# Attention's first five product groups placed ahead of the first layer's last transposes in TensorE's order

**Profile.** How to read it: one execution, slowest core, us unless ns; L and a number is a source line. 1 busy time by engine, 2 the same in 40 slices (tenths; PEclk the granted TensorE clock), 3 DMA queues, 4 the chain that set the end, 5 groups by cost and what they waited for, 6 DMA issues and landing times. The chain is left out here.

```text
span 1524.4 us, 28562 instructions
## 1 busy us (share of the span) xinstructions
PE 1450.3 (95%) x10037; PEld 1275.5 (84%) x10037; DVE 1002.2 (66%) x2354; ACT 845.0 (55%) x1983; POOL 568.9 (37%) x587
## 2 busy tenths in 40 slices
PE   5999997999999999999999999999998988999977
PEld 4899986898998998998999999999996866777755
DVE  4577864787687786786787777776775693222226
ACT  5788874665565565565565565565554222454335
POOL 2122320332232332332333233233234436777753
PEclk8999998999999999999999999999999799999999
DMA  3010100000000000000000000000001823333336
GB/s 115 7 37 2 43 9 22 8 15 8 8 15 8 8 15 8 8 15 8 8 17 5 8 22 1 8 22 1 5 1 59 207 49 111 102 104 104 101 123 237
DMA packets 47817, 63.02 MB, mean 41 GB/s; under 512 B 13232, under 2 KB 34560, under 8 KB 47552
## 3 DMA queue, kind: packets, MB, share of 16 engines
q1 hardware_dynamic: 40096, 40.49, 8.6%
q0 software_dynamic: 7584, 20.72, 4.4%
HBM read 44.54 MB, written 16.65 MB: 40 GB/s over the span
## 5 line engine op out<-in xcount | busy, mean ns | idle before, releaser
L1146 POOL TENSOR_TENSOR a_prob<-a_prob,a_inv 128x256 f32<-128x256 f32 (+6 forms) x224 | 282.9, 1269 | 563.0 <-DVE a_inv L1120 562.7
L1038 ACT ACTIVATE a_pthi<-psum 128x512 fp32r<-128x512 f32 (+3 forms) x384 | 180.1, 491 | 204.0 <-PE psum L1002 203.8
L1084 DVE TENSOR_TENSOR a_ptlo<-psum,a_pthi 128x512 fp32r<-128x512 f32 (+3 forms) x384 | 203.9, 549 | 51.9 <-ACT a_pthi L1038 50.9
L1065 ACT ACTIVATE a_prob<-psum,a_nmx 128x256 f32<-128x256 f32 (+6 forms) x224 | 178.1, 796 | 54.3 <-DVE a_nmx L1115 32.7
L1115 DVE TENSOR_REDUCE a_nmx<-psum 128x1 f32<-128x1024 f32 (+7 forms) x256 | 191.0, 752 | 9.0 <-ACT a_prob L1065 0.5
L1002 PE MATMUL psum<-ident,a_prob 128*128 128x128 f32 x1120 | 153.7, 274 | 3.0 <-ACT a_prob L1065 2.4
L1002 PEld LDWEIGHTS psum<-ident,a_prob 128*128 128x128 f32 x1120 | 129.5, 141 | 11.2 <-ACT a_prob L1065 3.0
L42 PE MATMUL psum<-a_qkhi 128*128 128x512 f32 (+4 forms) x384 | 137.6, 358 | 0.0
L44 PE MATMUL psum<-a_pthi,a_vlo 128*128 128x512 f32 (+3 forms) x384 | 132.6, 345 | 0.0
L43 PE MATMUL psum<-a_ptlo,a_vhi 128*128 128x512 f32 (+3 forms) x384 | 132.5, 345 | 0.0
L42 PE MATMUL psum<-a_pthi,a_vhi 128*128 128x512 f32 (+3 forms) x384 | 132.4, 345 | 0.0
(11 more groups left out here) (334 smaller groups left out, 4029.7 us busy)
## 6 DMA issues: line engine op xcount, KB each, us to landing
e_wr<-picked_rows SPq DMA_DIRECT2D x16, 512.0 KB, 9.6
e_wr<-in_moe_w SPq DMA_DIRECT2D x8, 512.0 KB, 6.0
g_xf<-in_xT SPq DMA_DIRECT2D x8, 256.0 KB, 3.8
x<-g_x SPq DMA_DIRECT2D x8, 256.0 KB, 2.1
aw_in<-in_aw_v SPq DMA_DIRECT2D x8, 256.0 KB, 2.8
aw_in<-in_aw_q SPq DMA_DIRECT2D x8, 256.0 KB, 2.7
aw_in<-in_aw_k SPq DMA_DIRECT2D x8, 256.0 KB, 2.8
aw_in<-in_aw_o SPq DMA_DIRECT2D x8, 256.0 KB, 2.8
```

Source lines behind the costliest of these rows:

```text
L1038: return nc.scalar.activation(out, of, ACT.Copy, scale=scale)
L1065: return nc.scalar.activation(probs(s)[:, 0:(t + 1) * P], scores(u, t), ACT.Exp, bias=stat(nmx, u, t), accum_out=stat(tot, u, t))
L1084: return nc.vector.tensor_tensor(out, of, hi.bitcast(F32), ALU.subtract)
L1146: nc.gpsimd.tensor_tensor(x, x, stat(inv, u, t).broadcast_to([P, (t + 1) * P]), ALU.mult).then_inc(pool_s, 1)
```

**Starting point.**

| what | value |
|---|---|
| time, median of 3 runs | 1523.68 us (1522.68 to 1524.38) |
| profiled execution: time, span | 1526.22 us, 1524.4 us |
| TensorE busy | 1450.3 us, 95% of the span |
| VectorE, ScalarE, GpSimd busy | 1002.2, 845.0, 568.9 us |
| 240 to 246 us: TensorE busy, granted clock | 3.36 of 6.00 us, 1.00 |
| 246 to 252 us | 0.12 of 6.00 us, 0.62 |
| 252 to 258 us | 3.88 of 6.00 us, 0.50 |
| 258 to 266 us | 8.00 of 8.00 us, 0.80 |
| 266 to 280 us | 13.96 of 14.00 us, 1.00 |
| one q, k or v group: ScalarE copy, VectorE subtraction | 0.60 us, 0.69 us |

**Reference program.**

```python
x = x + layernorm(first_layer(layernorm(x)))        # end of the first layer
x = rmsnorm(layernorm(x), ln1_w)                    # xx, transposed: input of attention
q = x @ q_w.T ; k = x @ k_w.T ; v = x @ v_w.T       # 16 heads of 128
p = softmax(causal(q @ k.T * scale)) ; o = p @ v    # per head
hid = y + o @ o_w.T                                 # then the experts
```

**Patch.** The five groups, in the order q, k (first 512 tokens), v, q, k (second 512), are issued by TensorE inside the first layer's block, between the transposes of unit 6 and those of unit 7. Each waits for the units that it reads and for the last first-layer reader of its PSUM bank; attention's TensorE list begins after them. Its step counter is made early, so that both blocks count on it. The other engines' lists stay as they were.

```diff
@@ -35,6 +35,7 @@
 HEADS = 16
 QHD = 192
 AW_AT = 210912
+FIRST_PRODUCTS = ((("qk", 0, 0), 6), (("qk", 0, 1), 4), (("v", 0, 0), 0), (("qk", 0, 2), 1), (("qk", 0, 3), 5))
 
 
 def product3(nc, out, w, x, first, last):
@@ -452,8 +453,33 @@
                 after(pe, (u, "hx1", "hx0"), *emptied("NX", u))
                 return turn("NX", hx)
 
+            def first_product_of_attention(n, k):
+                units = ((0, 2), (4, 6))[n[2] // 2] if n[0] == "qk" else (2 * n[2],)
+                after(pe, *((u, "xh0", "xh1", "xl0", "xl1") for u in units))
+                _, b, u = TURNS[k][-1]
+                after(pe, (u, *EMPTIED[b]))
+                xx, w_hi, w_lo = (keep["xx_hi"], keep["xx_lo"]), keep["aw_hi"], keep["aw_lo"]
+                for c in range(DC):
+                    if n[0] == "qk":
+                        _, head, part = n
+                        kind, g = "qk"[part % 2], part // 2
+                        cols = [x[:, c, :].rearrange("p (j b t) -> p j b t", j=4, b=2)[:, 2 * g:2 * g + 2, 0, :] for x in xx]
+                        last = product3(nc, psum[:, k, :], [w[kind][:, c, head * P:head * P + P] for w in (w_hi, w_lo)], cols,
+                                        c == 0, c == 1)
+                if n[0] == "v":
+                    for i in range(2):
+                        for c in range(DC):
+                            tile = [x[:, c, n[2] * 512 + i * P:n[2] * 512 + i * P + P] for x in xx]
+                            last = product3(nc, psum[:, k, i * 256:i * 256 + 256], tile, (w_hi["v"][:, c, :], w_lo["v"][:, c, :]),
+                                            c == 0, c == 1)
+                last.then_inc(keep["attn_tensor_steps"], 1)
+
             gate_weights()
             for n, u in ORDER["pe"]:
+                if (n, u) == ("nxT", NU - 1):
+                    pe.wait_ge(s_aw, 3)
+                    for first, k in FIRST_PRODUCTS:
+                        first_product_of_attention(first, k)
                 work(n, u).then_inc(pe_s, 1)
 
         @block.scalar
@@ -789,7 +815,8 @@
         nmx, tot, inv = (tb(f"a_{n}", [P, 16]) for n in ("nmx", "tot", "inv"))
         ident, y = keep["ident"], keep["y"]
         xx = (keep["xx_hi"], keep["xx_lo"])
-        pe_s, act_s, dve_s, pool_s = (asem(n + "_steps") for n in ("tensor", "scalar", "vector", "gpsimd"))
+        act_s, dve_s, pool_s = (asem(n + "_steps") for n in ("scalar", "vector", "gpsimd"))
+        pe_s = keep["attn_tensor_steps"]
         s_win = asem("weights_loaded")
 
         def parts(t):
@@ -885,6 +912,9 @@
 
         ORDER = {e: [n for _, n in sorted((AT[n] + LAP * lap, (n, lap)) for n in AT for lap in range(LAPS)
                                           if ENGINE[n[0]] == e and not done_earlier(n, lap))] for e in KINDS}
+        first = [(n, 0) for n, _ in FIRST_PRODUCTS]
+        assert set(ORDER["pe"][:len(first)]) == set(first) and all(BANK[n] == k for n, k in FIRST_PRODUCTS)
+        ORDER["pe"][:len(first)] = first
         COUNT = {(n, lap): k + 1 for e in ORDER for k, (n, lap) in enumerate(ORDER[e])}
         STEPS = {"pe": pe_s, "act": act_s, "dve": dve_s, "pool": pool_s}
 
@@ -1024,7 +1054,7 @@
                                         (w_hi["o"][:, h, :], w_lo["o"][:, h, :]), h == 0, h == 1)
                 return last
 
-            for n, lap in ORDER["pe"]:
+            for n, lap in ORDER["pe"][len(FIRST_PRODUCTS):]:
                 work(n, lap).then_inc(pe_s, 1)
 
         @block.scalar
@@ -1919,6 +1949,7 @@
         keep["ln2_row"] = nc.alloc_sbuf_tensor_at("ln2_row", [P, DC * P], F32, offset=late)
         keep["gate_w"] = nc.alloc_sbuf_tensor_at("gate_w", [P, DC, 16], F32, offset=late + 4 * DC * P)
         keep["s_norm_row"] = sem("norm_row_loaded")
+        keep["attn_tensor_steps"] = sem("attn_tensor_steps")
         gla_layer(nc, ctx, sb, sem, psum, keep, dram)
         attention_layer(nc, ctx, sb, sem, psum, keep, dram)
         experts(nc, ctx, sb, sem, psum, keep, dram)
```

**Predicted.** TensorE was taken to bound the kernel through its arrival at the first scores. These come 8.4 us sooner, 1 us is put down against it for the clock, and the rest carries to the end: 1516.3 us, range 1514.5 to 1519.5.

**Outcome.** The edit hardly moved the run time (-0.31%).

The changed kernel took 1519.86 us (median of 12 runs, 1517.31 to 1521.83) beside 1524.26 us before (1522.68 to 1527.65): a ratio of 0.9969, 95% interval 0.9960 to 0.9978. On 1524.26 us that is 4.7 us faster, between 3.4 and 6.1. The profiled execution took 1517.64 us, its span is 1515.8 us against 1524.4 us before. That pair is 8.6 us apart, more than the medians, and the experiments show why one trace of each is not enough here.

The account below looks back on a forecast made before the run.

Parts of the forecast that it names:

- TensorE's arrival at the first scores carries to the end: TensorE, busy without a break from the first scores until attention ends, sets the end by when it reaches them.
- the five groups fit ahead of unit 7's transposes: In TensorE's idle time after unit 6's transposes: five groups, 7.2 us at full clock, should end near 251.3.
- attention opens sooner: After unit 7's transposes: at the full clock these take 0.66 instead of 1.11 us, so attention opens near 254.7.
- the keys of the first scores are ready near 258.0: At attention's start: copies and subtractions begin only then; the keys, the fourth pair, are ready near 258.0.
- attention's opening: TensorE does its v group until 256.1, then waits; first scores move from 266.37 to about 258.0, 8.4 us.
- the clock: TensorE mostly idle from 251.3 to 258.0: half speed may take back 1 to 3 us; 1 was put down.
- The 9.82 us for five groups: Time of the five groups at attention's start before the change, 255.11 to 264.93, lengthened by the half clock.

**Why the prediction was right in direction and wrong in size.**

**The main cause of the outcome.** The kernel is 4.7 us faster (ratio 0.9969, interval 0.9960 to 0.9978) because TensorE computes the five groups in time in which it stood idle for the last unit's statistics, and attention no longer does. With the same groups computed early but computed again in attention the ratio was 1.0008 (0.9998 to 1.0017): it is the work taken out of attention that pays, not the idle time filled. From the start of unit 7's transposes to attention's last addition the two traces of the kernel before took 915.56 and 913.95 us, the two of the change 908.25 and 909.47, and the one with the groups computed twice 913.98.

**What held.** That TensorE's arrival at the first scores carries to the end: in the first pair of traces the scores came 6.83 us sooner (266.37 to 259.54) and attention's last addition 7.5 us (1167.44 to 1159.96), and in the eight traces of all six kernels 896.3 to 897.3 us pass from the first long score (of 320 keys) to that addition. That the five groups fit ahead of unit 7's transposes: they ended at 250.93, the transposes started at 251.71. That attention opens sooner, since the transposes take 0.66 us at the full clock instead of 1.11: the first copy ran at 254.46, forecast 254.7. That the keys of the first scores are ready near 258.0: their subtraction, which begins at 257.28, ends near 258.0.

**The step that failed: attention's opening.** The prediction let TensorE do its next v group at once, until 256.1, then wait for the keys and begin the scores near 258.0, 8.4 us sooner. The v group could not start: its PSUM bank still held the early v group until 256.76. With all five groups computed early, all five copies and subtractions begin only when attention opens, and TensorE waits for them. Three kernels show that this wait is the bound. With the early v group copied first, the v group started 1.0 us sooner after the transposes and the first scores came 1.3 us sooner. With two of the five groups computed again in that gap, the kernel took 0.9965 of before, no worse than with all five moved, although it does 2.9 us more work at the full clock there. And 14 products put in the gaps, whose result nothing reads, delayed nothing: the v group started 5.11 us after the transposes with them and without. With these 14 products the clock stayed full, and the first long score came 10.76 us after the transposes, where the prediction's steps put it at 10.24 (258.0 less 251.88, and 4.12 from the first scores to it as in the first trace before). So the wait by itself cost 0.5 us; it also left the gap in which the clock fell.

**The term of open size: the clock.** One us was put down for it. The gap behind the transposes, 4.45 us, is longer than the 2.12 us before, and in it the granted clock fell from 1.00 to 0.50. The v group then took 2.72 instead of 1.44 us, and in a second trace the first scores ran at the half clock too. With the 14 products in the gaps TensorE kept the clock at 1.00 and reached the first long score 10.76 us after the transposes instead of 12.00 and 12.75: at that place the price is 1.2 and 2.0 us. By attention's last addition 0.2 and 1.4 us of it are left (908.08 against 908.25 and 909.47), and in the timing the kernel with these products (0.9954) cannot be told from the one without (0.9969). So no run shows that 1 us was too little. For the first scores in the first trace the sum closes: 8.4 forecast, less 1.3 us of half clock in the v group, less 0.4 us for its late start (5.11 us after the transposes, where 4.68 would have met the forecast), is 6.7, and the distance from the transposes fell by 6.66 us (14.49 to 7.83).

**The base was one execution.** The 9.82 us for five groups were read from a trace in which the half clock lasted to 261.1. In a second trace of the same kernel it ended 2 us sooner, and the first scores came 13.47 instead of 14.49 us after the transposes, attention's last addition 913.95 instead of 915.56. So against that second trace 1 us of the forecast gain, and 0.5 us against the mean of the two, was the state of the clock in one execution. With two traces on each side the gain up to the long score is 18.10 - 12.38 = 5.7 us, and up to attention's last addition 5.9 (4.5 to 7.3, depending on the pair); the timing gives 3.4 to 6.1. The forecast 7.4 us lies above it. The wait and the base account for about 1 us of the difference between 7.4 and the measured 4.7; the rest is within the spread of the traces and of the timing, and is not attributed. The forecast time also started from 1523.68 us, the median of three runs, where twelve gave 1524.26.

The Trainium skill ("TensorE: Matmul & The Clock Gate", Part 1: The HAM clock gate) says that the moment at which the clock changes is not tied to the kernel's start, so that the same kernel gets a different number of slow matmuls from run to run. The traces agree: in two traces of the kernel before the granted clock read 0.50 and 0.62 from 256 to 260 us, at the same place in the program.

**What stays open.** Why the kernel that computes the groups twice reached the first scores 0.9 and 1.9 us sooner than the two traces before and yet is no faster: by attention's last addition it was level with the second of them, and where the lead went was not followed up. The traced executions of that kernel (1522.49 us), of the one that uses three of the five groups (1517.01) and of the one that copies the early v group first (1516.66) were each the fastest of their kernel, so these traces show fast executions and not typical ones. And from attention's last addition to the end the four traces of the kernel before and of the change took 355.0 to 357.0 us without order; this spread was not followed up.

**What to carry to other kernels.**

Work moved ahead of a hand-over leaves its results waiting there: count who must empty the PSUM banks, in which order, and what the next step needs of them, before counting the moved time as gained. Ask how much of the moved work the next engines can take over at once; here using three of the five groups bought as much as using all five, though all five were still computed early. And where a gap lets TensorE's clock fall, read the price from several executions and at the end of the phase, since one trace shows one fall of it, and part of a lead at the opening can be gone by the end.

**What the runs showed of the hardware.**

The granted clock behind the same gap is not the same in each trace. The kernel that computes the groups twice and the one that uses three of them give TensorE the same work up to attention's opening and the same gap of 2.12 us there. The first had a granted clock of 1.00 from 252 to 260 us; the second began attention's first group at the half clock, 0.63 us for 512 columns instead of 0.39.

Products whose result nothing reads can hold the clock: 14 of 512 columns in 3.8 us of TensorE's idle time kept it at 1.00 and brought the first long score 1.2 and 2.0 us forward. That they pay is not shown: 0.2 and 1.4 us were left at attention's last addition, and the kernel's time with them (ratio 0.9954) has an interval that overlaps the one without (0.9969).
